# Second attention: one batch of expert rows combined in each step

**Profile.** The page is one execution under the profiler, slowest core; times in us unless marked ns, Lnnn a source line. Parts: engine busy times, 40 slices in busy tenths (PEclk is TensorE's granted clock), DMA queues, the critical chain, the costliest instruction groups (busy, mean ns, idle before and its releaser), DMA issues.

```text
span 346.1 us, 8233 instructions
## 1 busy us (share of the span) xinstructions
PE 331.1 (96%) x3203; PEld 261.9 (76%) x3203; DVE 198.5 (57%) x634; ACT 146.5 (42%) x348; POOL 63.8 (18%) x104
## 2 busy tenths in 40 slices
PE   7989999999999999998989999997979999999996
PEld 6656767777777767676779999985758789798885
DVE  4566778867867686865731122126896777651500
ACT  2445545556455453553331321111447666542400
POOL 4300304010101010101300000055973521200000
PEclk9999999999999999999999999999889999999999
DMA  8976150730001000063073999912100022123000
GB/s 230 339 218 221 28 218 15 287 137 3 15 2 45 2 7 11 3 212 122 30 244 114 308 349 326 271 40 66 41 15 2 11 76 84 26 60 95 32 30 30
DMA packets 26216, 37.78 MB, mean 109 GB/s; under 512 B 2918, under 2 KB 22614, under 8 KB 25942
## 3 DMA queue, kind: packets, MB, share of 16 engines
q1 hardware_dynamic: 23490, 34.21, 30.5%
q0 software_dynamic: 768, 1.84, 1.9%
q10 hardware_dynamic: 1920, 1.21, 1.3%
HBM read 32.62 MB, written 3.72 MB: 105 GB/s over the span
## 4 chain that ended last, share of the span: by engine, by line
PE 84%; DVE 9%; issue 2%; POOL 2%; DMA 1%; ACT 1%; DVEq 0%; POOLq 0%
PE ps L751 8%; PE ps L761 8%; PE ps L896 7%; PE ps L548 7%; PE ps L875 7%; PE ps L498 6%; PE ps L590 6%; PE ps L470 5%; PE ps L569 5%; PE ps L669 2%; PE ps L564 2%; PE ps L813 2%; PE ps L490 2%; PE ps L829 2%; PE ps L521 1%
## 5 line engine op out<-in xcount | busy, mean ns | idle before, releaser
L1522 POOL TENSOR_TENSOR rstd<-veps,neghalf 112x1 f32<-112x1 f32 x32 | 18.8, 589 | 145.5 <-DVE veps L1220 145.3
L1014 ACT ACTIVATE heads<-ps 125x896 f32<-125x896 f32 x34 | 29.3, 915 | 13.8 <-PE ps L569 13.8
L751 PEld LDWEIGHTS ps<-xT,ring 128*128 128x128 f32 x256 | 29.8, 192 | 1.9 <-ACT xT L967 1.5
L751 PE MATMUL ps<-xT,ring 128*128 128x112 f32 x256 | 30.1, 275 | 1.0 <-ACT xT L967 1.0
L1264 DVE TENSOR_REDUCE mneg<-ps 112x2 f32<-112x750 f32 x32 | 29.7, 928 | 0.0
L761 PE MATMUL ps<-ring,heads 128*112 128x256 f32 x128 | 28.9, 379 | 0.0
L548 PE MATMUL ps<-heads 32*112 32x375 f32 (+2 forms) x384 | 27.0, 391 | 0.1
L498 PE MATMUL ps<-w_in,ctxT 128*125 128x256 f32 x96 | 25.7, 392 | 0.1
L569 PE MATMUL ps<-heads 32*125 32x224 f32 x384 | 25.6, 354 | 0.0
L896 PE MATMUL ps<-heads,ring 128*128 128x256 f32 x112 | 25.4, 383 | 0.0
L761 PEld LDWEIGHTS ps<-ring,heads 128*112 128x112 f32 x128 | 22.0, 177 | 4.4
(11 more groups left out here) (178 smaller groups left out, 593.4 us busy)
## 6 DMA issues: line engine op xcount, KB each, us to landing
ring<-in_L_ffn_W SPq DMA_DIRECT2D x16, 1024.0 KB, 6.7
ctxT<-in_ctxT SPq DMA_DIRECT2D x8, 375.0 KB, 11.3
heads<-in_L_ffn_W SPq DMA_DIRECT2D x2, 1024.0 KB, 9.0
ring<-x_by_odd_rows_dram SPq DMA_DIRECT2D x4, 448.0 KB, 4.0
ctxV<-in_ctx SPq DMA_DIRECT2D x1, 1500.0 KB
ring<-in_mask SPq DMA_DIRECT2D x1, 1312.5 KB, 7.1
expert_in_dram<-eo SPq DMA_DIRECT2D x1, 896.0 KB, 10.9
b2row<-in_L_ffn_b SPq DMA_DIRECT2D x8, 112.0 KB, 7.7
```

The costliest lines, as they stand in the source:

```text
L751: mm = pe.matmul(o[:, f * S:(f + 1) * S], w1e[e % RING][:, k, ft * P:(ft + 1) * P], xT[:, k, e * S:(e + 1) * S], start=k == 0, stop=k == D ...
L1014: act.activation(weights(b, step)[0:KC, js.start:js.stop, :], o[0:KC, :, 0:2 * QW], ACT.Exp, scale=DK ** -0.5).then_inc(free, 1)
L1522: g.tensor_tensor(rstd[:, b:b + 1], veps[:, b:b + 1], neghalf[:, b:b + 1], ALU.pow)\
```

**Starting point.**

- Median of 3 runs: 348.35 us (346.65 to 348.5)
- Profiled execution, its own time: 347.86 us
- Profiled span: 346.1 us
- Busy: TensorE, VectorE, ScalarE, GpSimd: 331.1, 198.5, 146.5, 63.8 us
- Mean granted TensorE clock: 0.99

**Computes.**

```python
# x: (8, 112, 256), ctx: (8, 375, 256)
x = x + xattn(layernorm(x), ctx, ctx)                 # 16 heads
x = x + moe(layernorm(x))                             # 8 experts, one for each token, with a gate
x = x + xattn1(layernorm(x), ctx, ctx, mask)          # one head of 256
x = x + ffn(layernorm(x))

def xattn1(q_in, k_in, v_in, mask, Wq, bq, Wk, bk, Wv, bv):
    q = q_in @ Wq + bq
    k = k_in @ Wk + bk
    v = v_in @ Wv + bv
    scores = q @ k.T / math.sqrt(16)
    scores = scores + (1.0 - mask)[:, None, :] * -10000.0
    return softmax(scores) @ v
```

**Patch.** VectorE combines one batch in each step, up to step 6, where it combined two in steps 3 and 4. GpSimd's separate loop of first roots and gathers is merged into the loop over steps, with the root of a step's combined batch first, then a gather, the product row of the batch before the step's, the root of the second norm, and the bias additions. One projection of a context chunk on TensorE moves from step 2 to step 0.

```diff
-GATHER_AHEAD = 2
...
-CTX_IN_SECOND = {2: 1}
+CTX_IN_SECOND = {0: 1}
...
 def combined_in(i):
-    return {0: (1,), 1: (2,), 2: (3,), 3: (4, 5), 4: (6, 7)}.get(i, ())
+    return (i + 1,) if i + 1 < NB else ()
...
             for b in range(BY_PRODUCT):
                 gather(b, idx_others, LAST_SLOT)
-            for i in range(GATHER_AHEAD, NB + GATHER_AHEAD):
-                root(3, i - GATHER_AHEAD)
-                if i == GATHER_AHEAD:
-                    g.wait_ge(eo_stored[1], 16 * (E // 2))
-                if i + 1 < NB:
-                    gather(i + 1, idx_get, T)
-                if i == GATHER_AHEAD:
-                    g.wait_ge(ld["at1rows"], 32)
-                if GATHER_AHEAD + 1 <= i < GATHER_AHEAD + 6:
-                    by_column_row(i - GATHER_AHEAD - 1)
-                if GATHER_AHEAD + 2 <= i < GATHER_AHEAD + 7:
-                    g.wait_ge(xn_ready, ROWS_DONE[3, i - GATHER_AHEAD - 2])
-                    plus(i - GATHER_AHEAD - 2, 0, xbv_ready)
+            root(3, 0)
+            g.wait_ge(eo_stored[1], 16 * (E // 2))
+            gather(BY_PRODUCT, idx_get, T)
             for i in range(FFN_STEPS):
-                if 5 <= i < NB:
-                    by_column_row(i)
+                for b in combined_in(i):
+                    root(3, b)
+                if i + BY_PRODUCT + 1 < NB:
+                    gather(i + BY_PRODUCT + 1, idx_get, T)
+                if 0 <= i - 1 < NB:
+                    by_column_row(i - 1)
                 if 0 <= i - 4 < NB:
                     root(4, i - 4)
-                if 5 <= i < NB:
-                    plus(i, 0, xbv_ready)
+                if i == 3:
+                    g.wait_ge(ld["at1rows"], 32)
+                if 0 <= i - 3 < NB:
+                    g.wait_ge(xn_ready, ROWS_DONE[3, i - 3])
+                    plus(i - 3, 0, xbv_ready)
                 if 0 <= i - 5 < NB:
                     g.wait_ge(xn_ready, ROWS_DONE[4, i - 5])
                     plus(i - 5, 1, xb2_ready)
```

**Effect.** The edit hardly moved the run time (-0.36%).

The changed kernel takes 347.0 us (median of 22 runs, 346.58 to 348.04) against 348.32 us for the kernel before in the same comparison (22 runs, 346.65 to 349.93). The ratio is 0.9964, with a 95% interval of 0.9952 to 0.9976: faster by 0.36%, some 1.25 us. The profiled execution took 347.03 us with a span of 345.2 us.

A forecast was written before the change was run, and what follows sets the result against it. VectorE's combines ahead of the first attention sum were taken as the limit, with TensorE the chain afterwards. Of 3.25 us of TensorE wait and low clock, 1.9 us was to be kept, giving 346.5 us, range 344.4 to 348.8.

The forecast's parts named there:

- TensorE waits behind the paired combines, and then runs slow: Second attention, ahead of the second attention sum: TensorE waits 1.8 us, then runs 2.9 us at granted clock 0.50.
- the first attention sum comes 2.0 to 2.3 us earlier: Second attention: two combines move behind the first sum, which comes 2.0 to 2.3 us earlier after the late column's delay.
- 3.15 us were forecast for the two combines: Two combines at 252.34 to 255.49, moved behind the first attention sum, could bring it forward by 3.15 us.
- a late first column pays back part: GpSimd's first query-column product moves behind a root and a 1.00 us gather; first scores begin about 1.05 us later.
- a wait that it had anyway: VectorE already waited 0.25 us at the first scores, so the late column's net delay is about 0.85 us.
- the way to a slower kernel: TensorE idles some 2.5 us in step 2, its clock falls, second wait in step 6: about 349.5 us; slower chance 0.16.
- the 1.9 us that was to be kept of 3.25 us of wait and low clock: Around the second attention sum: of TensorE's 3.25 us of wait and low clock, 1.9 us is kept as gain.
- absorb both moved combines in idle time: Steps 5 and 6: VectorE, busy 2.24 of 5.00 us in 263 to 268, can absorb about 2.8 us.
- the slow stretch behind the wait was counted at 1.45 us: After TensorE's 1.8 us wait, 2.9 us at granted clock 0.50 costs another 1.45 us.
- The chance for a gain over 0.5%: Whole kernel: faster by over 0.5%, given chance 0.50.
- the band within 0.5%: Whole kernel: time changes by no more than 0.5% either way, given chance 0.34.
- the chunk in step 0 pays little by itself: Step 0: the moved chunk fills an idle place but pays little, as the chain runs through GpSimd and VectorE.

**Why the prediction was right, and which term was mis-sized.**

The main cause of the gain: VectorE no longer combines two batches in each of steps 3 and 4 ahead of the first attention sum. The stage is measured from VectorE's bias sum for the last expert to TensorE's context sum of batch 3; it lasts 31.87 us in the kernel before and 30.36 us in the changed one. Two pairs of runs differ in the pairing alone. With the combines paired again in the changed kernel it took 351.81 us (ratio to the kernel before 1.011) and not 347.0 us (0.9964), and the stage lasted 34.18 us. With GpSimd's first product row also moved ahead of its root and gather it was 349.13 us (1.003) with the combines paired and 346.96 us (0.9967) with them spread, and 32.22 against 30.00 us of stage. With the combines spread and the context chunk put back into step 2 the stage lasted 30.37 us, so its gain does not need the chunk's move.

- **That TensorE waits behind the paired combines, and then runs slow, was right.** The wait of 1.8 us was gone after the change. In two traces of the kernel before (waits of 1.8 and 2.45 us), and in two of three runs with paired combines under other edits, a stretch near granted clock 0.50 followed it. The third, the kernel before with only the context chunk moved to step 0, kept full level behind 1.79 us of wait. The Trainium skill, "TensorE: Matmul & The Clock Gate", section "HAM oscillation — how this bites in real kernels", describes a matmul loop that waits for data ahead of each tile and starts every tile at the lower level. The traces agree in most cases, and that third run shows that not every wait brings it.
- **That the first attention sum comes 2.0 to 2.3 us earlier was right.** It came 2.06 us earlier, counted from the start of the stage. From the first score read-out to that sum's reciprocal VectorE took 6.83 us and not 9.99: 3.16 us less, where 3.15 us were forecast for the two combines.
- **That a late first column pays back part was right, and it paid back a little more.** The first scores began 1.10 us later; 1.05 us was expected. VectorE was to catch up 0.2 us of that in a wait that it had anyway. It caught up 0.07 us: the next gated add began 1.03 us later. The late column also made TensorE wait 2.2 us between steps 2 and 3 and then run 2.9 us at 0.50, with a second wait of 0.6 us in step 6, which the prediction had named as the way to a slower kernel. It did not make the kernel slower: with the context chunk put back into step 2 the clock stayed at full level there, behind a wait of 2.45 us, and the stage lasted 30.37 us, as long as with the slow stretch. VectorE was the chain, so TensorE could be slow.
- **The mis-sized term is the 1.9 us that was to be kept of 3.25 us of wait and low clock.** The runs give 1.25 us (0.24 to 0.48% of the time), the stage 1.51 us. Both parts were smaller than counted.
  - The wait: VectorE was to absorb both moved combines in idle time that it had at 263 to 268 us. Only that of batch 7 falls near it. The combine of batch 6 stands in step 5, ahead of the second attention sum and of the score read-out that frees TensorE's next bank. It took 1.26 us, and the lead of 2.06 us at the first sum was 0.79 us at the second. The same shows at full clock: 31.16 us of stage in the kernel before with the chunk moved, 30.37 us in the changed kernel with the chunk put back, 0.79 us apart.
  - The clock: the slow stretch behind the wait was counted at 1.45 us. The kernel before with the chunk moved has the same wait and no slow stretch, and its stage is 0.71 us shorter (31.16 against 31.87 us). The two traces agree up to the wait's end, so in this pair the slow stretch cost 0.71 us, half of what was counted. With the 0.79 us that makes 1.50 us, beside 1.51 us of stage measured.
- **The chance for a gain over 0.5% was set too high.** The gain of 0.36% lies in the band within 0.5%, which was given 0.34 against 0.50. The time of 347.0 us lies 0.5 us above the 346.5 us forecast, inside its range.
- **That the chunk in step 0 pays little by itself holds for the stage and stays open for the whole time.** Alone on the kernel before it gave a ratio of 1.0004 (0.9974 to 1.0034). Its trace was 0.71 us shorter in the stage, with the clock at full level behind the wait; whether the chunk causes that, or chance, stays open. The changed kernel with the chunk put back took 347.95 us (0.9988, 0.9953 to 1.0022), with a stage as short as the changed kernel's. In its trace 0.71 of the 0.8 us more stand ahead of the stage.

Taking the late column away as well gained little. With the first product row ahead of GpSimd's root and gather, VectorE's wait of 1.13 us was gone, but VectorE's next normalisation and gated add then ran beside GpSimd's gather and product and took 0.82 and 0.94 us, where they had taken 0.57 and 0.47. Only 0.36 us of the stage was won, and the time, 346.96 us (ratio 0.9967), is no better.

GpSimd's new order by itself does not help. With paired combines and the early product row, the order and the chunk alone made the kernel slower than before: 349.13 us, ratio 1.003 (1.0005 to 1.0055). With that row late as in the change, the stage was 1.96 us longer still (34.18 against 32.22 us), and VectorE also waited 0.4 us for the last gather. By the program, the order lets the combines be spread, because the roots of the second norm had stood behind all first roots; no run spreads them under the old order. Spreading them then more than pays for it (30.00 against 32.22 us of stage, both with the product row early).

**What to carry to other kernels.**

Work on a saturated side engine is best placed by what waits for it: moving two batches of it behind the first consumer gained 2.06 us there, but one of them stood ahead of the next hand-over of the same engine, so 1.26 us of it came back. Idle time of that engine takes up moved work only where the work falls into it; one of the two batches did. Before shortening a chain further, look at what the following instructions will then run beside: 1.13 us of removed wait gave 0.36 us of stage. And read idle time and clock apart: here TensorE's idle time stayed at 4 us, and a slow stretch of 2.9 us was free where VectorE was the chain and cost about 0.7 us behind a wait on the chain.

**What the runs showed of the hardware.**

VectorE's gated add of expert rows, with two inputs in SBUF, takes 0.47 us away from GpSimd's elementwise instructions and up to 1.24 us beside them. In the kernel before (timeline):

```profile
247.36 0.47 DVE L1409 SCALAR_TENSOR_TENSOR xres<-xn,gate,xres 112x256 f32<-112x256 f32 x1
...
248.15 0.74 POOL L1597 TENSOR_TENSOR ring<-xn,browL 112x256 f32<-112x256 f32 x1
...
248.62 1.24 DVE L1409 SCALAR_TENSOR_TENSOR xres<-xn,gate,xres 112x256 f32<-112x256 f32 x1
...
248.83 0.73 POOL L1589 TENSOR_TENSOR xres<-xres,browL 112x256 f32<-112x256 f32 x1
```

The second add started inside GpSimd's product and ended 0.30 us behind GpSimd's following bias sum. The first ran beside a gather that GpSimd issued (247.12, 1.00 us). The Trainium skill, "SBUF — State Buffer", section "SBUF: two separate sides", says that a VectorE instruction with two SBUF inputs and a GpSimd instruction that reads SBUF take a shared port pair in turn, whichever starts first for its whole length. The trace agrees: 1.24 us against 0.47 us. Over the five such adds it is 3.8 us before and 2.8 us in the changed kernel, where GpSimd's bias sums stand two steps later (the first starts 17.05 us into the stage, against 10.40 us). How much of the gain that is, no run here isolates.
